# Output-factor products in one group over four PSUM banks, with the weight rounding, context split, merges and bias rows placed anew

**Trace summary.** One profiled execution on the slowest core, in us unless ns is written; L12 is line 12 of the kernel. 1 busy time (PEld: TensorE's weight loads), 2 busy tenths in 40 slices (PEclk: granted clock), 3 DMA queues, 4 the chain that ended last, 5 costly groups with the idle time before them and its releaser, 6 DMA issues.

```text
span 159.8 us, 3578 instructions; the slowest of 8 cores (157.9 to 159.8 us)
## 1 busy us (share of the span) xinstructions
PE 149.6 (94%) x1386; PEld 107.6 (67%) x1386; DVE 105.5 (66%) x285; ACT 73.6 (46%) x185; POOL 26.5 (17%) x42
## 2 busy tenths in 40 slices
PE   4999999995999999995999989999999999999993
PEld 1334855463576779764789767979937986588492
DVE  0247733889709959999998586562425795981882
ACT  3021554750944726619328375165022354536561
POOL 3141000606010401445200000000070004010100
PEclk9999999999999999999999999999999999999999
DMA  3999999999600007994000025003220350000001
GB/s 86 205 262 277 181 260 260 212 340 287 274 10 0 0 8 172 267 314 205 5 8 6 0 33 234 0 0 133 63 71 4 131 131 4 4 2 2 4 0 66
DMA packets 5318, 18.06 MB, mean 113 GB/s; under 512 B 1227, under 2 KB 1619, under 8 KB 4214
## 3 DMA queue, kind: packets, MB, share of 16 engines
q1 hardware_dynamic: 5302, 17.83, 40.0%
HBM read 16.45 MB, written 1.32 MB: 111 GB/s over the span
## 4 chain that ended last, share of the span: by engine, by line
PE 43%; DVE 19%; DMA 14%; issue 11%; SPq 7%; ACT 3%; POOL 0%; POOLq 0%; DVEq 0%; ACTq 0%
DMA ctx_raw<-in_ctxT 14%; PE bank L1151 6%; PE bank L1222 5%; PE bank L1230 4%; PE bank L1174 4%; PE bank L1290 3%; DVE pr L781 3%; PE bank L1203 3%; PE bank L1317 2%; PE bank L1130 2%; SPq L275 2%; SPq L278 2%; PE bank L1190 2%; DVE negmax L766 2%; DVE w_amax L806 1%
## 5 line engine op out<-in xcount | busy, mean ns | idle before, releaser
L513 ACT ACTIVATE pT<-bank 128x512 f32<-128x512 f32 x16 | 9.6, 601 | 12.9 <-PE bank L1203 12.9
L507 ACT ACTIVATE pr<-bank,negmax 128x252 f32<-128x252 f32 x32 | 14.7, 472 | 0.0
L781 DVE TENSOR_SCALAR pr<-pr,rinv 128x252 f32<-128x252 f32 x32 | 13.4, 460 | 0.6
L491 ACT ACTIVATE v<-bank 128x512 f32<-128x512 f32 (+1 forms) x16 | 9.6, 598 | 8.1 <-PE bank L1174 4.2
L482 ACT ACTIVATE kT<-bank 128x504 f32<-128x504 f32 x16 | 9.6, 598 | 6.6 <-PE bank L1151 6.6
L788 DVE COPY oT<-bank 128x256 f32<-128x256 f32 x8 | 3.4, 423 | 13.3 <-PE bank L1222 13.3
L1203 PE MATMUL bank<-ident,pr 128*128 128x128 f32 x64 | 10.2, 281 | 2.0 <-DVE pr L782 1.9
L432 POOL TENSOR_TENSOR rstd<-var,minus_half 128x1 f32<-128x1 f32 (+1 forms) x4 | 2.5, 618 | 55.2 <-DVE var L676 41.9
L1203 PEld LDWEIGHTS bank<-ident,pr 128*128 128x128 f32 x64 | 7.1, 140 | 6.2 <-DVE pr L782 2.8
L505 ACT ACTIVATE pr<-shift 128x8 f32<-128x8 f32 x16 | 3.4, 215 | 17.0 <-DVE shift L768 17.0
L416 POOL TENSOR_TENSOR w_q<-w_raw,w_unit 128x1024 bf16<-128x1024 f32 x4 | 7.7, 1920 | 21.2 <-DVE w_raw L834 21.2
(11 more groups left out here) (163 smaller groups left out, 350.5 us busy)
## 6 DMA issues: line engine op xcount, KB each, us to landing
w_ipa<-in_W_ipa SPq DMA_DIRECT2D x2, 768.0 KB, 19.1
ctx_raw<-in_ctxT SPq DMA_DIRECT2D x2, 514.0 KB, 14.1
a_wq<-in_Wq SPq DMA_DIRECT2D x2, 512.0 KB, 15.1
a_wv<-in_Wv SPq DMA_DIRECT2D x2, 512.0 KB, 14.6
a_wo<-in_Wo SPq DMA_DIRECT2D x1, 1024.0 KB, 12.0
w_raw<-in_w_fc SPq DMA_DIRECT2D x1, 1024.0 KB, 8.6
w_raw<-in_w_proj SPq DMA_DIRECT2D x1, 1024.0 KB, 10.7
b_wq<-in_b_Wq SPq DMA_DIRECT2D x1, 1024.0 KB, 8.1
```

The costliest lines, as they stand in the source:

```text
L491: act.activation(v[j // G % 2][0:m, j % G, :], value_bank(j)[0:m, :], ACT.Copy).then_inc(S["v_done"], 1)
L507: m = act.activation(pr[q][:, b, 0:ORG], s_view[q][:, b, 0:ORG], ACT.Exp, bias=negmax[q][:, 0, b:b + 1], accum_out=sums[q][:, 0, b:b + 1])
L781: dve.tensor_scalar(pr[q][:, b, 0:ORG], pr[q][:, b, 0:ORG], rinv[q][:, 0, b:b + 1], None, ALU.mult)
```

**Starting point.**

| what | value |
|---|---|
| time, median of 3 runs | 161.5 us (161.23 to 161.83) |
| time of the profiled execution | 162.13 us |
| its span, slowest core | 159.8 us (cores 157.9 to 159.8) |
| PE busy | 149.6 us, 94% |
| DVE busy | 105.5 us, 66% |
| ACT busy | 73.6 us, 46% |
| GpSimd (POOL) busy | 26.5 us, 17% |
| granted TensorE clock | 1.0 on every core |
| share of the chain that ended last | PE 43%, DVE 19%, DMA 14%, issue 11% |
| PE busy in 72 to 81 us | 7.44 of 9.00 us (DVE 8.69) |
| PE busy in 81 to 90 us | 9.00 of 9.00 us (DVE 6.75) |
| start of PE's last probability transposes, from the chain | 109.17 us |

**Reference program.**

```python
x = x + xattn(layernorm(x), ctx_768)      # 16 heads of 64, 252+4 keys per item; q, k, v and o weights
                                          # each get a low-rank term: W + down @ up * alpha / 32
x = x + attn(layernorm(x))                # causal, T = 64, with a learned relative term per head
x = x + ffn(layernorm(x))                 # 256 -> 1024 -> 256
...
def block_quant(v, m_bits, bk):           # on x, the hidden layer, w_fc and w_proj, blocks of 32
    amax = jnp.max(jnp.abs(vb), axis=-1, keepdims=True)
    e = jnp.floor(jnp.log2(jnp.maximum(amax, tiny)))
    scale = jnp.exp2(e - m_bits)
    q = jnp.round(vb / scale) * scale
...
h = gelu(block_quant(x) @ block_quant(w_fc).T + b_fc)
y = block_quant(h) @ block_quant(w_proj).T + b_proj
```

**Change tried.** The four products of the output factors (`lora_product("o", j)`) were made two at a time, in steps 2 and 4, in banks 7 and 6 by turns. They are now made together in step 4, behind `pv(2)` and `pv(3)`, in banks 0, 1, 6 and 7; the keys of step 8 and the values of step 9 wait for the merges out of banks 0 and 1. On DVE the merges into Wo move from steps 3 and 4 to steps 4 and 5, the casts of the second context tile from step 0 to step 2, the merges into the second half of Wk ahead of the first maxima, the units, sums and transposes of the weights are spread over steps 2 to 12, the sum of the relative coefficients goes ahead of the first self-attention queries, and the hidden bias and the two small identities go from step 8 to step 14. GpSimd finishes the weights two steps apart, each one behind a given normalisation. ACT copies the keys ahead of the exponentials in step 5. The stores and loads of the bias rows go later in the DMA queue.

```diff
@@ -231,7 +231,7 @@
         k_bank, v_bank, s_bank, pt_bank, pv_bank, turn = bank[0], bank[1], bank[2:4], bank[4], bank[5], bank[6:8]
         s_view = [a[:].rearrange("p (b j) -> p b j", b=TB) for a in s_bank]
         wo_bank = [bank[7], bank[1]]
-        lora_bank = dict(zip(MERGES, (bank[n] for n in (0, 1, 2, 3, 4, 5, 4, 5, 6, 7, 6, 7, 7, 6, 7, 6))))
+        lora_bank = dict(zip(MERGES, (bank[n] for n in (0, 1, 2, 3, 4, 5, 4, 5, 6, 7, 6, 7, 0, 1, 6, 7))))
         ipa_bank = [bank[2], bank[7]]
         t6, t7 = turn
@@ -349,8 +349,6 @@
             for w, key in ((b_wr, "b_Wr"), (b_wq, "b_Wq"), (b_wk, "b_Wk"), (b_wv, "b_Wv")):
                 sp.dma_start(w[:], d[key]).then_inc(S["ld_b"], 16)
-            sp.wait_ge(S["fc_part"], 3)
-            sp.dma_start(fcrow_dram.rearrange("n k p -> k n p"), fc_part[:]).then_inc(S["fcrow_stored"], 16)
             image_values(3)
             sp.wait_ge(S["nd_zero"], 2)
@@ -358,14 +356,17 @@
                 for h in range(RB):
                     row = q * RH + h * NB
                     sp.dma_start(b_nd[q][row:row + NB, h, :], d["b_nd"]).then_inc(S["ld_nd"], 16)
+            sp.wait_ge(S["v_full"], STEPS)
+            sp.dma_start(b_wp[:], d["b_Wproj"]).then_inc(S["ld_wp"], 16)
+            sp.wait_ge(S["fc_part"], 3)
+            sp.dma_start(fcrow_dram.rearrange("n k p -> k n p"), fc_part[:]).then_inc(S["fcrow_stored"], 16)
+
+            sp.wait_ge(S["wt_done"], 4)
+            skew(0)
             sp.wait_ge(S["fcrow_stored"], 16)
             sp.wait_ge(S["fcrow_zero"], 1)
             for n in range(3):
                 sp.dma_start(fcrow[32 * n:32 * n + 1, :], fcrow_dram[n:n + 1].rearrange("n k p -> n (k p)")).then_inc(S["fcrow_done"], 16)
-
-            sp.wait_ge(S["v_full"], STEPS)
-            sp.dma_start(b_wp[:], d["b_Wproj"]).then_inc(S["ld_wp"], 16)
-            skew(0)
             skew(1)
             sp.wait_ge(S["y_done"], 1)
             sp.dma_start(out[0:P, :], yo[0][:]).then_inc(S["stored"], 16)
@@ -413,6 +414,8 @@
                 a, cols, part = weight_piece(f)
                 pool.wait_ge(S["wq_sum"], f + 1)
+
+                pool.wait_ge(S["p_norm"], 2 * f + 6)
                 pool.tensor_tensor(w_q[:, a, cols].rearrange("p (n k) -> p n k", k=BLK), w_raw[:, a, cols].rearrange("p (n k) -> p n k", k=BLK),
                                    w_unit[:, a, part].unsqueeze(2).to_broadcast([P, W_BLOCKS // 2, BLK]), ALU.subtract).then_inc(S["wq_done"], 1)
@@ -445,10 +448,8 @@
                     values_low()
                 if i == 3:
                     split_ctx(1)
-                if i in (7, 8):
-                    finish_weights(i - 7)
-                if i in (10, 11):
-                    finish_weights(i - 8)
+                if i % 2 and i >= 9:
+                    finish_weights((i - 9) // 2)
             stage_b_zeros()
             inverse_root(3, slice(1, 2))
@@ -600,10 +601,12 @@
             exps(1)
             for i in range(STEPS):
-                if i % 2 and i < STEPS - 1:
+                if i % 2 and i < STEPS - 1 and i != 5:
                     exps(i + 1)
                 if 0 < i < STEPS - 3:
                     key_copy(i + 3)
+                if i == 5:
+                    exps(i + 1)
                 if i == 2:
                     image_keys_copy(1)
                 if i + G < STEPS:
@@ -966,9 +969,9 @@
             values_low()
             merge("v", 2)
             merge("v", 3)
-            maxima(0)
             merge("k", 2)
             merge("k", 3)
+            maxima(0)
             maxima(1)
             norm(0)
             keys_low(1)
@@ -976,9 +979,6 @@
             for i in range(STEPS):
                 if i:
                     norm(i)
-                if i == 8:
-                    hidden_bias()
-                    lifting_identities()
                 if i == 9:
                     add_bias("a", 0)
                     add_bias("a", 1)
@@ -986,17 +986,21 @@
                     a_residual(0)
                     b_input(0)
                 if i == 13:
+                    r_copy(0)
                     bq_copy(0, 0)
                 if i == 15:
                     bq_copy(0, 1)
+                if i == 5:
+                    merge("o", 2)
+                    merge("o", 3)
                 if i % 2 and i < STEPS - 1:
                     maxima(i + 1)
                     maxima(i + 2)
                 if i == 0:
                     merge("q", 2)
                     merge("q", 3)
+                if i == 2:
                     ctx_high(1)
-                if i == 2:
                     weight_units(0)
                 if i == 3:
                     weight_sums(0)
@@ -1004,33 +1008,31 @@
                     weight_units(1)
                 if i == 5:
                     weight_sums(1)
+                if i == 6:
                     weight_units(2)
-                if i == 6:
+                if i == 7:
                     weight_sums(2)
+                if i == 8:
                     weight_units(3)
-                if i == 7:
+                    weight_transposes(0)
+                if i == 9:
                     weight_sums(3)
+                    weight_transposes(1)
+                if i == 11:
+                    weight_transposes(2)
                 if i == 12:
+                    weight_transposes(3)
                     add_bias("b", 0)
                 if i % 2 == 0 and i:
                     head_outputs(i // 2 - 1)
-                if i == 3:
+                if i == 4:
                     merge("o", 0)
                     merge("o", 1)
-                if i == 4:
-                    merge("o", 2)
-                    merge("o", 3)
-                if i == 8:
-                    weight_transposes(0)
-                    weight_transposes(1)
-                if i == 10:
-                    weight_transposes(2)
                 if i == 11:
                     bxnT_copy(0)
-                if i == 12:
-                    weight_transposes(3)
-                if i == 13:
-                    r_copy(0)
+                if i == 14:
+                    hidden_bias()
+                    lifting_identities()
             head_outputs(STEPS // 2 - 1)
             a_residual(1)
@@ -1066,8 +1068,8 @@
             lora_bank_free = {("v", 2): ("lora_merged", nth("v", 0)), ("v", 3): ("lora_merged", nth("v", 1)),
                               ("k", 2): ("q_done", 1),
-                              ("q", 2): ("lora_merged", nth("k", 2)), ("q", 3): ("lora_merged", nth("k", 3)), ("o", 0): ("ipa_done", 4), ("o", 1): ("q_done", 2),
-                              ("o", 2): ("lora_merged", nth("o", 0)), ("o", 3): ("lora_merged", nth("o", 1))}
+                              ("q", 2): ("lora_merged", nth("k", 2)), ("q", 3): ("lora_merged", nth("k", 3)), ("o", 0): ("k_done", 8), ("o", 1): ("v_done", 9),
+                              ("o", 2): ("q_done", 2), ("o", 3): ("ipa_done", 4)}
             def lora_product(key, j):
@@ -1140,6 +1142,9 @@
                     pe.wait_ge(S["ctx_split"], t + 1)
                 wait(pe, S["k_done"], i - 1 if i < G else i)
+                if i == 8:
+
+                    pe.wait_ge(S["lora_merged"], nth("o", 0))
                 cols = slice(h * P, (h + 1) * P)
                 parts = ((wk_hi[:, 0, cols], ctx_hi[t]), (wk_hi[:, 0, cols], ctx_lo[t]), (wk_lo[:, 0, cols], ctx_hi[t]),
                          (wk_hi[:, 1, cols], ctx_re[t]), (wk_lo[:, 1, cols], ctx_re[t]))
@@ -1163,6 +1168,9 @@
                     pe.wait_ge(S["k_done"], j + 3)
                 else:
                     pe.wait_ge(S["v_done"], j - 1 if j <= G + 1 else j)
+                if j == 9:
+
+                    pe.wait_ge(S["lora_merged"], nth("o", 1))
                 at, cols = slice(tile * P, (tile + 1) * P), half_of(n)
                 parts = ((ctx_hi[t], wv_hi[:, 0, cols]), (ctx_hi[t], wv_lo[:, 0, cols]), (ctx_lo[t], wv_hi[:, 0, cols]),
                          (ctx_re[t], wv_hi[:, 1, cols]), (ctx_re[t], wv_lo[:, 1, cols]))
@@ -1481,21 +1489,18 @@
                         a_project(0, part)
                 if i + G < STEPS:
                     values(i + G)
-                if i == 4:
-                    lora_product("o", 2)
-                    lora_product("o", 3)
                 if i % 2 == 0 and i:
                     pv(i - 2)
                     pv(i - 1)
+                if i == 4:
+                    for j in range(4):
+                        lora_product("o", j)
                 if i % 2 == 0 and i + 2 < STEPS:
                     scores(i // 2 + 1)
                 transposes(i)
                 if i == 1:
                     queries(1)
                     image_products(1)
-                if i == 2:
-                    lora_product("o", 0)
-                    lora_product("o", 1)
                 if i == 5:
                     queries(2)
                 if i == 9:
```

**Predicted.** PE was taken to bound the kernel, busy 94% of the span. Waits won, minus 4.4 us, plus 0.7 gave minus 3.7; with 0.3 taken off that for new small waits, the forecast was 158.1 us, range 156.6 to 160.4.

**Effect.** Faster: a run takes 2.8% less time than it did.

The changed kernel takes 157.3 us (157.03 to 157.83) where the kernel before takes 161.5 us: a ratio of 0.9721, 95% interval 0.9674 to 0.9768, so 4.2 us or 2.8% faster. The profiled execution took 157.03 us with a span of 155.0 us; all eight cores lie between 153.8 and 155.0 us, before between 157.9 and 159.8.

A forecast was written before the change was run, and what follows sets the result against it.

The forecast's parts named there:

- The key copy at step 8: In the loop, one sum and one unit pass less ahead of the maxima removes PE's key copy wait: minus 1.7 us.
- step 12: In the loop, PE's key copy wait there goes as a weight transpose moves behind the maxima: minus 0.4 us.
- The second normalisation: Early in the loop, PE's wait for DVE's second normalisation goes: minus 1.9 us.
- The place of the casts: Casting the second context tile in step 2, where DVE idles 3.7 us, removes the whole 1.9 us normalisation wait.
- The relative coefficients: PE's wait for them goes, since they are summed while DVE waits for the queries: minus 0.4 us.
- The hidden bias and identities ahead of the last normalisation: At the loop's end, these 1.6 us on DVE make the last normalisation late for PE: plus 0.7 us.
- The products in one group: In the loop, keys and values newly wait for the merges, which should end before PE comes to them.
- New small waits: An allowance for new small waits, no place given: 0.3 us off the gain.
- The side that did not come: Merges before step 5's maxima cost steps 4 to 6 a microsecond each; with end loss and late load 163 us; slower 0.08.

The follow-up runs named there:

- the one of 806.36 us: The profiled execution of the changed kernel with only the two casts of the second context tile back in step 0; its other three executions took 158.52 to 159.06 us.

**Why the prediction was right, and where its terms were off.**

The forecast was 158.1 us, a gain of 3.4, by waits of TensorE (PE) that the new order on VectorE (DVE) would take away, less one new wait; measured were 157.3 us, 4.2 less than 161.5.

The main cause: TensorE had been idle in four places of the loop over the cross attention. In three of them VectorE's list held other work ahead of maxima that ScalarE waited for, or of the sum of the relative coefficients that TensorE waited for; in the fourth, VectorE's scaling of the second normalisation ran at a quarter of its speed beside GpSimd. The change moved that work. From the first transposes of the probabilities to the last, TensorE's loop went from 74.1 to 70.1 us, and what stands ahead of the loop and behind it kept its length. The largest part, 2.9 us in all (2.0 in step 7, 0.2 just ahead of it, 0.75 in step 11), is the rounding of the feed-forward weights on VectorE and GpSimd: with it alone put back in its old places, ScalarE again stood 2.5 us idle for the shift of step 8, TensorE again waited 1.7 us for the key copy behind those exponentials, and the loop took 3.1 us longer. (The whole time of that kernel was that of the kernel before, a ratio of 0.9995 with an interval of 0.9951 to 1.0039, although its loop was 1.0 us shorter by distance and its span at full clock 1.2 us shorter; this difference stays open. On two of its cores the granted clock also fell to 0.50 behind that wait, which cost them 1.6 us more.)

Point by point:

- **The key copy at step 8, forecast minus 1.7.** The forecast said that ScalarE's copy came late because VectorE had two rounding passes too many ahead of the maxima. Right in cause, under-sized: by distance, the time from the start of one group of matmuls to that of a later one, it was 2.0 us. The step that was mis-sized is reading the label as the price. The trace counts a wait from a modelled end of the matmuls before it, and a matmul group whose printed time is 0.60 to 0.66 us lets the next one start 0.36 to 0.41 us behind its own start. The same holds at step 12: forecast minus 0.4, measured minus 0.75. Left out of the forecast: two small int32 passes of the rounding took 0.87 us each beside a GpSimd pass and 0.18 us each without it, about 1.4 us (an estimate) of VectorE's delay ahead of those maxima. How the 2.0 us divides between fewer passes and no GpSimd pass beside them was not run.
- **The second normalisation, forecast minus 1.9.** Wrong in size, and the forecast named both a load and GpSimd's subtractions without saying which one it was. The 1.9 us was that of the slowest core alone, the only one on which VectorE had also waited (0.42 us) for the load of the context tile. The other seven waited 1.4 us, worth 1.58 by distance. With the casts left where they were and GpSimd's two subtractions held back, the scaling took 0.61 us instead of 2.54 and the starts of TensorE's first and second transposes were 2.8 to 3.0 us apart on seven cores, as in the changed kernel (4.4 before); on the eighth, where VectorE waited 1.01 us for the load, they were 3.56 apart. So GpSimd is the cause on all cores, and the load adds to it only where it lands late. The Trainium skill (SBUF — State Buffer, Who interferes with whom) says that VectorE and GpSimd contend for one pair of SBUF ports, held by whichever started first for its whole instruction, and that a scaling by a scalar is among the instructions that can take it. The trace agrees: on one core the two subtractions (1.29 and 1.26 us) ran from 35.04 to 37.67 us, and the two scalings ran from 35.28 to 37.82.
- **The place of the casts.** The forecast gave the whole wait to it. With the casts alone put back the cores at full clock took 0.7 us longer, not 1.6, and the two transposes started 3.64 us apart, not 4.4. The rest most likely comes from the merges into the second half of Wk, which the change put into an idle stretch of VectorE ahead of the first maxima, and which the forecast left out; this was read from the trace and not run alone.
- **The relative coefficients, forecast minus 0.4.** Measured minus 0.42 by distance; this part was not run alone.
- **The hidden bias and identities ahead of the last normalisation, forecast plus 0.7.** Right in cause: TensorE waits 0.86 us for that normalisation in the changed kernel, 1.02 by distance. With these seven small operations put back in step 8 the distance was 1.0 us shorter. Part of the 0.3 us that is missing is a misread row: the forecast let TensorE want the normalisation at 109.17 us, which is the end of the projection ahead of the last transposes in the chain; the transposes themselves started at 109.01, and with that its own sum gives 0.9.
- **The products in one group.** The forecast held that keys and values would not wait for the merges. They do not; this part alone in the kernel before gave a ratio of 1.0009 (0.9976 to 1.0042).
- **New small waits, forecast plus 0.3.** The scores of the second pair of heads now wait 1.02 us for ScalarE's exponentials. It costs nothing new: from the first scores to the second it is 5.89 us on one core after and 5.83 on one before, where TensorE waited for the Wk merges instead (0.35 us by the label, and more inside the group of factor products, 1.68 us from its start to the next matmuls, now 1.06). So this term came to nothing.
- **The side that did not come.** That the four merges ahead of the maxima of step 5 would delay steps 4 to 6: from TensorE's transposes of step 4 to those of step 7 it is 12.35 us in the changed kernel, 12.51 before. Nor did a late load take the gain back: the last transposes start 4.1 us nearer to the first, and the time behind them is unchanged.

With distances in place of labels the sum is minus 1.6, 0.1, 0.2, 2.0, 0.75 and 0.4, plus 1.0, so minus 4.1, against 4.2 measured. The forecast lay only 0.8 us off partly because its errors cancelled: it counted 0.3 too much gain at the second normalisation and 0.3 too little cost at the end of the loop, and on the other side 0.3 too little at step 7 and 0.35 at step 11, 0.3 for waits that cost nothing, and 0.3 of small gains that it left out.

**What to carry to other kernels.**

Where a saturated engine shares a loop with in-order helpers, list what stands in each helper's queue ahead of the operation that the saturated engine waits for, and move only that: here taking some 3 us of rounding from ahead of one pair of maxima, and a GpSimd pass from beside it, was worth 2 us, and regrouping products on the busy engine was worth nothing. Look beside the late operation too, not only ahead of it: a pass that takes several times what the same pass takes elsewhere (0.87 against 0.18 us, 2.54 against 0.61) has a neighbour. Price a wait by the distance from start to start beside the same distance where there is no wait, on several cores, not by its label on the slowest one. Before filling a late slot with many tiny operations, see whether an earlier step has idle time: seven of them in the last steps cost 1.0 us of the loop, and in step 8 they made TensorE wait for nothing (whether the whole time gains from that was not shown).

**What the runs showed of the hardware.**

A scaling of two 128x252 tiles on VectorE took 0.61 us alone and 2.54 us beside two subtractions on GpSimd, and 0.61 us again when those were held back. A small int32 pass over 128x32 took 0.18 us alone and 0.87 us beside GpSimd's rounding pass, ending with it to 0.03 us. Additions with both inputs in SBUF were hit too, and here the two engines took turns in losing: the two bias additions of 128x256 took 0.75 us before, where no GpSimd pass ran. In the changed kernel a rounding pass of GpSimd starts 0.22 us behind them. On four cores they took 2.47 us and the pass 1.96, on the other four they took 0.75 us and the pass 2.30; TensorE waited for neither. So the change did not remove this contention but moved it to places where TensorE did not wait for it.

The granted clock as recorded does not tell of every slow execution: the one of 806.36 us had 1.00 on every core, with matmuls 0.62 us apart instead of 0.23 on one core and about 1.3 us apart on another.
